# Banded attention in blocks of 64 queries, two units a sequence instead of three

**Profiler page.** How to read it: one execution, slowest core, us unless ns; L and a number is a source line. 1 busy time by engine, 2 the same in 40 slices (tenths; PEclk the granted TensorE clock), 3 DMA queues, 4 the chain that set the end, 5 groups by cost and what they waited for, 6 DMA issues and landing times. The chain is left out here.

```text
span 5099.8 us, 96336 instructions
## 1 busy us (share of the span) xinstructions
PE 4178.3 (82%) x29234; PEld 2827.8 (55%) x29234; DVE 3519.5 (69%) x9009; ACT 3015.9 (59%) x6398; POOL 2369.8 (46%) x1619
## 2 busy tenths in 40 slices
PE   6888788887888879879986886998898856767898
PEld 5777555554777646536643553663565444543574
DVE  6999677776999868738854885884686552642573
ACT  6888687885888756627744774763566312312453
POOL 5999411111999766527721223761675041060130
PEclk8999999997999989989997998999999967868999
DMA  4000288884000000000002440000000223222000
GB/s 172 0 0 0 70 295 277 289 274 138 0 0 0 0 14 0 0 18 1 0 5 67 101 103 14 0 0 12 7 0 4 80 33 78 80 40 74 13 1 22
DMA packets 213226, 291.17 MB, mean 57 GB/s; under 512 B 31942, under 2 KB 134556, under 8 KB 210204
## 3 DMA queue, kind: packets, MB, share of 16 engines
q1 hardware_dynamic: 200732, 278.25, 17.2%
q0 software_dynamic: 12288, 10.49, 1.4%
HBM read 141.35 MB, written 147.33 MB: 57 GB/s over the span
## 5 line engine op out<-in xcount | busy, mean ns | idle before, releaser
L2358 POOL TENSOR_TENSOR l0b_S<-l0b_sim 128x1024 f32<-128x1024 f32 x256 | 479.6, 1912 | 128.0 <-ACT l0b_sim L2422 110.6
L2358 POOL TENSOR_TENSOR l0a_S<-l0a_sim 128x1024 f32<-128x1024 f32 x256 | 479.9, 1915 | 71.6 <-ACT l0a_sim L2422 56.9
L2391 PE MATMUL l0b_WT<-ident,l0b_w 128*128 128x128 f32 x2048 | 271.8, 290 | 69.6 <-DVE l0b_w L2497 63.0
L2391 PE MATMUL l0a_WT<-ident,l0a_w 128*128 128x128 f32 x2048 | 269.9, 288 | 70.5 <-DVE l0a_w L2497 63.5
L2440 ACT ACTIVATE l0b_SG<-l0b_S 128x1024 f32<-128x1024 f32 x256 | 263.4, 1029 | 91.7 <-DVE l0b_w L2497 81.3
L2440 ACT ACTIVATE l0a_SG<-l0a_S 128x1024 f32<-128x1024 f32 x256 | 263.4, 1029 | 89.6 <-DVE l0a_w L2497 79.1
L2497 DVE SCALAR_TENSOR_TENSOR l0b_w<-l0b_S,l0b_best,l0b_SG 128x1024 f32<-128x1024 f32 x256 | 308.4, 1275 | 10.2 <-issue 6.4
L2497 DVE SCALAR_TENSOR_TENSOR l0a_w<-l0a_S,l0a_best,l0a_SG 128x1024 f32<-128x1024 f32 x256 | 308.5, 1275 | 9.7 <-issue 5.8
L2391 PEld LDWEIGHTS l0b_WT<-ident,l0b_w 128*128 128x128 f32 x2048 | 243.6, 149 | 92.8 <-DVE l0b_w L2497 92.1
L2391 PEld LDWEIGHTS l0a_WT<-ident,l0a_w 128*128 128x128 f32 x2048 | 240.5, 148 | 94.9 <-DVE l0a_w L2497 94.2
L853 ACT ACTIVATE l0att_XS<-l0att_XP 128x768 f32<-128x768 f32 x256 | 224.3, 876 | 78.3 <-PE l0att_XP L694 74.0
(11 more groups left out here) (655 smaller groups left out, 12138.6 us busy)
## 6 DMA issues: line engine op xcount, KB each, us to landing
shifted_rows<-l0att_XS SPq DMA_DIRECT2D x256, 384.0 KB, 3.2
l0att_BD<-shifted_rows SPq DMA_DIRECT2D x256, 256.0 KB, 3.5
expert_sums<-nothing SPq DMA_DIRECT2D x32, 528.0 KB, 15.2
strip_rows<-l1att_part SPq DMA_DIRECT2D x256, 64.0 KB
l1att_strips<-strip_rows SPq DMA_DIRECT2D x32, 512.0 KB
l2ac_back<-expert_sums SPq DMA_DIRECT2D x32, 256.0 KB, 4.1
l2bc_back<-expert_sums SPq DMA_DIRECT2D x32, 256.0 KB, 4.2
enter_raw<-L_attn_w SPq DMA_DIRECT2D x4, 512.0 KB, 6.9
```

Of the source, the lines that this page charges most:

```text
L2358: pool.tensor_tensor(S[:, h, :].rearrange("p (a c) -> p a c", a=NK), a, c, ALU.add).then_inc(sm["summed"], 1)
L2391: o = pe.matmul(WT[:, n // 4, (n % 4) * P:(n % 4 + 1) * P], w[:, h % W_RING, n * P:(n + 1) * P], ident[:, :], start=h == 0 and n % 4 == 0, ...
```

**Old kernel.**

| what | value |
|---|---|
| time before, median of 3 runs (lowest, highest) | 5092.4 us (5082.98, 5092.76) |
| profiled execution, own time | 5101.57 us |
| its span | 5099.8 us |
| PE / DVE / ACT / POOL busy, share of the span | 82% / 69% / 59% / 46% |
| four stretches of banded attention begin at | 1787, 2240, 3112, 3565 us, about 360 us each |
| copies of the values of a phase (L1680), 16, first and last start | 1830.9 and 2124.1 us: 19.55 us a sequence |

**Computes.**

```python
def local_attention(q, k, v):                 # WINDOW = 64
    bq = q.reshape(b, h, w, WINDOW, d) * QK_SCALE
    bk, bv = (look_around(bk), look_around(bv))   # the block before, then the own block: 128 keys
    sim = jnp.einsum('bhwid,bhwjd->bhwij', bq, bk)
    mask = (i < j) | (i > j + WINDOW) | (j == -1)
    sim = jnp.where(mask, -jnp.finfo(sim.dtype).max, sim)
    attn = jax.nn.softmax(sim, axis=-1)
    return jnp.einsum('bhwij,bhwjd->bhwid', attn, bv)
# around it: h = shift_token(x); q, k, v = split(h @ wqkv); q, k = l2norm(q) * qs, l2norm(k) * ks
# q, k = rotary_xpos(q, k); x = x + local_attention(q, k, v) @ wo
```

**Change tried.** Each half of a sequence becomes one unit of 8 heads by 128 queries by 128 keys. Within a unit the two blocks of 64 queries have their own 128 keys (block before, own block), so scores are matmuls of 64 queries by 128 keys, and value products are matmuls of 64 query columns. Key block zero is a zeroed column range of KT, masked by an extra matmul with `none`. The value rows of shifted blocks are put in VX by two SyncE transfers a sequence. The maxima are two instructions a unit, and the order on every engine is new: norms come early in a sequence, values last. ScalarE no longer copies queries; VectorE does, besides the ETb copies.

```diff
-        QKT = ph.sb("QKT", [P, 2, 4, L])
-        E0, E1 = ph.sb("E0", [P, NH, P]), ph.sb("E1", [P, NH, L])
+        QT, KT = ph.sb("QT", [P, 4, L]), ph.sb("KT", [P, 4, 64 + L])
+        E0, E1 = ph.sb("E0", [P, NH, P]), ph.sb("E1", [P, NH, P])
+        VX = ph.sb("VX", [P, 2, 2, NH, HD])
...
+                def move_values(n, par):              # SyncE
+                    sp.wait_ge(sm["v_copied"], n + 1)
+                    if not (isinstance(n, int) and n < 2):
+                        sp.wait_ge(sm["valued"], 2 * n - 2)
+                    sp.dma_start(VX[64:P, par, :, :, :], V[0:64, par, :, :, :]).then_inc(sm["v_moved"], 16)
+                    sp.dma_start(VX[0:64, par, 1, :, :], V[64:P, par, 0, :, :]).then_inc(sm["v_moved"], 16)
...
                 def score(n, u):
...
-                        pe.matmul(S[:, b, 0:heads * w], identb[:, :], m, start=True, stop=False, skip_group_check=True)
-                    for g in range(heads):
+                        pe.matmul(S[:, b, :], twice[64 * b:64 * b + 64, :], mask[64 * b:64 * b + 64, :, :], start=True, stop=False,
+                                  skip_group_check=True)
+                    if u == 0:
                         for b in range(2):
                             rows = slice(64 * b, 64 * b + 64)
-                            last = pe.matmul(S[:, b, g * w:(g + 1) * w], QKT[rows, 0, base + g, t * P:(t + 1) * P],
-                                             QKT[rows, 1, base + g, t * 64:t * 64 + w], start=False, stop=True,
-                                             skip_group_check=True)
+                            before = S[0:64, b, :].rearrange("p (g k) -> p g k", g=4)[:, :, 0:64]
+                            pe.matmul(before, twice[rows, 0:64], none[rows, :, :], start=False, stop=False, skip_group_check=True)
+                    for g in range(4):
+                        for half in range(2):
+                            at = u * P + 64 * half
+                            for b in range(2):
+                                rows, out = slice(64 * b, 64 * b + 64), slice(64 * half, 64 * half + 64)
+                                last = pe.matmul(S[out, b, g * P:(g + 1) * P], QT[rows, g, at:at + 64], KT[rows, g, at:at + P],
+                                                 start=False, stop=True, skip_group_check=True)
...
                 def attend(n, par, u, at):
-                    pe.wait_ge(sm["v_copied"], n + 1)
...
+                    if u == 0:
+                        pe.wait_ge(sm["v_moved"], 32 * (n + 1))
...
-                    for g in range(4 if u == 0 else 2):
-                        pair = g if u == 0 else 2 * (u - 1) + g
-                        for c in range(1 if u == 0 else 2):
+                    for g in range(4):
+                        for half in range(2):
+                            own = (VX, V)[half][:, par, u, :, :]
                             for k in range(2):
-                                last = pe.matmul(OV[64 * k:64 * k + 64, min(u, 1), pair * P:(pair + 1) * P],
-                                                 V[:, par, c, 2 * pair + k, :], ET[:, g if u == 0 else 2 * g + c, :],
-                                                 start=c == 0, stop=u == 0 or c == 1)
+                                to = g * P + 64 * half
+                                last = pe.matmul(OV[64 * k:64 * k + 64, u, to:to + 64], own[:, 2 * g + k, :],
+                                                 (ETa, ETb)[k][:, g, 64 * half:64 * half + 64], start=True, stop=True)
...
                 def sequence(n, par):                 # TensorE, after the change
                     pe.wait_ge(sm["copied0"], use(n, 0))
                     pe.wait_ge(sm["copied1"], use(n, 0))
                     score(n, 1)
+                    turn_unit(n, 0, use(n, 0))
                     if not last_one(n):
                         pe.wait_ge(sm["v_copied"], n + 1)
                         project(n + 1, 1 - par, 1)
+                    attend(n, par, 0, use(n, 0))
+                    if not last_one(n):
+                        turn_qk(n + 1, 0, use(n, 1))
                     if not first(n):
+                        output(n - 1, 1 - par)
+                    if not last_one(n):
+                        pe.wait_ge(sm["copied0"], use(n, 1) + 1)
+                        pe.wait_ge(sm["copied1"], use(n, 1) + 1)
+                        score(n + 1, 0)
                         pe.wait_ge(sm["squared"], 2 * n + 4)
                         project(n + 2, par, 0)
+                    turn_unit(n, 1, use(n, 2))
+                    attend(n, par, 1, use(n, 2))
                     if not last_one(n):
+                        turn_qk(n + 1, 1, use(n, 3))
                         values(n + 1, 1 - par)
```

More of the change, by code:

```diff
@@ L89, in constants @@
     out["causal"] = np.where(kk <= q, 0.0, -1e30).astype(f)
-    out["band"] = np.where((kk <= q) & (kk >= q - 64), 0.0, -1e30).astype(f)
+    r = np.arange(P)[:, None] % 64
+    key = np.arange(P)[None, :]
+    out["band"] = np.where((key >= r) & (key <= r + 64), 0.0, -1e30).astype(f)
     def rope8(inv):
@@ L1378, in window_attention @@
         qs = ph.sb("qs", [P, 2, 2, HD])
-        band = ph.sb("band", [P, 2, L])
-        identb = ph.sb("identb", [P, P], BF)
-        mask0, mask1 = ph.sb("mask0", [P, 4, P], BF), ph.sb("mask1", [P, 2, 192], BF)
+        band = ph.sb("band", [P, P])
+        twice = ph.sb("twice", [P, P], BF)
+        mask, none = ph.sb("mask", [P, 4, P], BF), ph.sb("none", [P, 4, 64], BF)
         back = ph.sb("back", [P, 1])
@@ L1393, in window_attention @@
         names = ("loaded cleared tables back_set staged qk_made v_made squared m_made ssummed clipped logged inverted "
-                 "doubled halved refined rotated qk_ready v_copied scored maxed exped turned0 turned1 copied0 "
+                 "doubled halved refined rotated qk_ready v_copied v_moved scored maxed exped turned0 turned1 copied0 "
                  "copied1 valued recips weighed kept0 kept1 final added").split()
@@ L1399, in window_attention @@
         flat = (lambda ap: ap.rearrange("p w (h c) -> p w h c", c=HD))
+        E = (E0, E1)
         def first(n):
@@ L1407, in use @@
         def use(n, k):
-            if last_one(n) and k > 2:
+            if last_one(n) and k > 1:
                 k -= 1
-            return 1 + 5 * n + k
-        def used(n):
-            return 2 if first(n) else 1 + 5 * n
+            return 2 + 4 * n + k
         def sequences(engine, body):
@@ L1433, in _ @@
                 load(sp, qs[:, :, :, :], W["qk_scale_rows"], sm["loaded"])
-                load(sp, band[:, :, :], A["band"], sm["loaded"])
+                load(sp, band[:, :], A["band"], sm["loaded"])
+                def move_values(n, par):
[4 more added lines that the diff above has]
+                    sp.dma_start(VX[0:64, par, 1, :, :], V[64:P, par, 0, :, :]).then_inc(sm["v_moved"], 16)
+                sp.wait_ge(sm["cleared"], 2)
+                move_values(0, 0)
+                move_values(1, 1)
+                with sp.Fori(0, (NB - 2) // 2) as i:
+                    for s in range(2):
+                        move_values(2 * i + 2 + s, s)
             @block.gpsimd
@@ L1438, in _ @@
                 pool.memset(xs[:, :, :], 0.0).then_inc(sm["cleared"], 1)
-                pool.memset(E1[:, :, :], 0.0).then_inc(sm["cleared"], 1)
+                pool.memset(VX[0:64, :, 0, :, :], 0.0).then_inc(sm["cleared"], 1)
+                pool.memset(KT[:, :, 0:64], 0.0).then_inc(sm["cleared"], 1)
                 pool.memset(back[:, :], 10.0 * float(np.log(2.0))).then_inc(sm["back_set"], 1)
-                pool.tensor_copy(identb[:, :], ident[:, :]).then_inc(sm["tables"], 1)
+                pool.tensor_tensor(twice[:, 0:64], ident[:, 0:64], ident[:, 64:P], ALU.add).then_inc(sm["tables"], 1)
+                pool.tensor_tensor(twice[:, 64:P], ident[:, 0:64], ident[:, 64:P], ALU.add).then_inc(sm["tables"], 1)
+                pool.memset(none[:, :, :], -1e30).then_inc(sm["tables"], 1)
                 pool.wait_ge(sm["loaded"], loads)
-                pool.wait_ge(sm["cleared"], 2)
+                pool.wait_ge(sm["cleared"], 3)
                 for g in range(4):
-                    pool.tensor_copy(mask0[:, g, :], band[:, 0, 0:P]).then_inc(sm["tables"], 1)
-                for g in range(2):
-                    pool.tensor_copy(mask1[:, g, :], band[:, 1, 64:L]).then_inc(sm["tables"], 1)
+                    pool.tensor_copy(mask[:, g, :], band[:, :]).then_inc(sm["tables"], 1)
                 for t in range(2):
@@ L1469, in weigh @@
                 def weigh(n, u):
[L1470 to L1475, removed]
+                    pool.wait_ge(sm["recips"], 2 * n + u + 1)
+                    share = rec[:, 8 * u:8 * u + 8].rearrange("p (h o) -> p h o", o=1).broadcast_to([P, NH, P])
+                    pool.tensor_tensor(E[u][:, :, :], E[u][:, :, :], share, ALU.mult).then_inc(sm["weighed"], 1)
```

(170 more changed lines are left out.)

13 lines of the change are left out of this document (3 added, 10 removed).

**After the run.** The edit saved 0.94% of the run time.

| | before | after |
|---|---|---|
| time, median of 5 (lowest, highest) | 5084.59 us (5082.98, 5092.76) | 5038.62 us (5030.35, 5052.06) |
| profiled execution, own time | 5101.57 us | 5034.27 us |
| its span | 5099.8 us | 5032.4 us |

The ratio is 0.9906, 95% interval [0.9887, 0.9926]: the kernel became faster by 46 us (38 to 57). The median of 5092.4 us given before the prediction is that of the first three of the same five runs of the kernel before.

A forecast was written before the change was run, and what follows sets the result against it. TensorE's stream was taken to bound the loop: middle 17.5 us plus 0.6 us stall made 18.1 us, 1.45 us less per sequence, 93 us over 16 sequences and 4 phases. Forecast 5000 us, range 4930 to 5080.

The forecast's parts named there:

- a saving of 1.45 us in each of 64 sequences: Banded attention loop: 18.1 us a sequence instead of 19.55, times 16 sequences and 4 phases, 93 us.
- TensorE's work would fall from 19.55 us a sequence to 15.9 to 19.4 us, middle 17.5.: TensorE in the banded loop: one turning fewer, scores and values from smaller tiles; the range depends on how tiles run.
- The stated sum: TensorE's projections, values, output, turnings, scores and value products per sequence after the change, given as 15.9 to 19.4 us.
- four turnings: TensorE per sequence: five turnings cost 4.8 us; two units instead of three remove one of eight blocks, about 0.97 us.
- TensorE's own stream sets the loop, before and after.: Steady loop of banded attention: TensorE, busy 176.64 of 180 us before, sets the 19.55 us per sequence.
- VectorE stays at 15.3 to 15.9 us a sequence.: VectorE in the banded loop: it loses one copy and gains one, so its work stays at 15.3 to 15.9 us.
- The transfer of 384 KB to a second copy of the values stalls TensorE by 0.6 us a sequence.: New transfer of values to VX: 384 KB landed in 3.2 us elsewhere; 0.6 us of stall added per sequence.
- 4.7 us of other work to hide the transfer: After the values' copy, a unit's score, a turning and a projection were to hide the VX transfer, some 4.7 us.
- A pace set by the weight loads: Value products on TensorE: 3.4 us a sequence if weight loads hold the pace, 1.7 if column time counts; no separate chance.

**Why the prediction was right in direction and off by half.**

The measured outcome is 46 us (0.9%) faster, 5039 us; forecast were 5000 us, 92 us faster, from a saving of 1.45 us in each of 64 sequences. The main cause of the smaller gain is that the loop hardly became shorter, 19.31 us a sequence instead of the forecast 18.1: where TensorE had set the pace, two rings of hand-overs between engines, one through a blocked VectorE instruction and one through a transfer, each hold it at 19.2 to 19.3 us.

- *TensorE's work would fall from 19.55 us a sequence to 15.9 to 19.4 us, middle 17.5.* Its busy time fell from 19.2 to 16.5 us, in the lower half of that range. The 32 score instructions with 64x64 tiles took 1.10 us, the time of four tiles at once, and a pair of value products started every 0.06 us. The stated sum doesn't come out of its terms, though: 3.6 + 1.7 + 1.7 for projections, values and output, 3.8 for four turnings, 1.7 to 3.4 each for scores and value products make 14.2 to 17.6 us. The 1.7 us more have no named term; the matmuls that put the mask into the scores, which the terms leave out, take 0.7 us of them.
- *TensorE's own stream sets the loop, before and after.* Here the prediction failed. It was so before (176.64 of 180 us busy). After the change TensorE stood idle 2.8 of 19.31 us, and the loop was set by rings through several engines.
- *VectorE stays at 15.3 to 15.9 us a sequence.* It rose to 159.79 / 180 x 19.31 = 17.1 us. The copies came out as counted; what was missed is the clip, a small instruction that raises 16 sums of squares to at least 1e-24. The new order puts it early in GpSimd's 2.36 us addition, and it ends only when that ends: 1.62 us on average, where it was 0.50. In the kernel before the clip already took 0.33 to 0.64 us beside other small instructions of 0.17 us; the prediction did not ask what it waited for.
- *The transfer of 384 KB to a second copy of the values stalls TensorE by 0.6 us a sequence.* 0.9 us is seen. That the sizes are close is partly luck: the prediction counted on 4.7 us of other work to hide the transfer, only 3.0 us did, and the 0.6 us were worked out from neither. And this wait and the clip's ring lie beside each other, so they do not add.

That two stalls hold the loop, each at nearly the same length, is shown by removing them. With the clip made a reduction, which is not blocked, the kernel took 5041 us; without the transfer 5040 us; with both 4986 us and 18.5 us a sequence, against 5039 us as changed. With the clip replaced and the products that need no transfer put first, a kernel with the same result, it took 4996 us. With the transfer in place and the clip blocked, the new order of the products alone left it at 5035 us. As changed, the four loops gave only 13 us in all; with both stalls gone they gave 64, still less than the 93 us that the forecast took from them.

The rest comes from the ends of the four phases, which the forecast had not priced separately: together 10 us less before the first copy of the values and 21 us less behind the last one, where the third unit trailed. The forecast had the right side, but its 92 us were to come from the loop, and most of the 46 us came from the ends. That the time lies well within the stated 4930 to 5080 us is therefore partly luck: the 13 us of the loops alone would have brought the forecast's 5092 us only to 5079.

For the clip, the Trainium skill, page "SBUF — State Buffer", section "Who interferes with whom", says that a VectorE `tensor_scalar` that enters a mode using both its ports, and a GpSimd instruction, exclude each other for the whole instruction, and that `tensor_reduce` never contends on this chip. The trace agrees: the clip as TENSOR_SCALAR ended within 0.04 us of GpSimd's instruction, and as TENSOR_REDUCE it took 0.19 us in the middle of one. That the ports are the reason is the page's statement; the runs show the two durations.

**What to carry to other kernels.**

When one engine's work is cut by a seventh, don't price the loop by that engine alone: follow one whole round through the waits of all engines, since a ring of hand-overs can be next in line at almost the old length. Two stalls that hide each other show as two edits that are each worth nothing; try them together before dropping either. And when a reordering moves a small VectorE instruction beside a long GpSimd one, look at its duration against its twins': 0.5 us for 16 elements where others take 0.17 is a warning, and another instruction form can free it, though it pays only once nothing else holds the loop.

**What the runs showed of the hardware.**

- A TENSOR_SCALAR of 16 elements a partition took 0.17 to 0.18 us with GpSimd idle or in the last 0.1 us of its instruction, and up to 2.08 us when it started early in a TENSOR_TENSOR of GpSimd; it then ended 0.03 to 0.04 us behind GpSimd's instruction. A TENSOR_REDUCE of 32 elements in its place took 0.185 to 0.189 us in all 66 cases of one layer, in the middle of GpSimd's instruction too.
- 32 f32 matmul instructions with 64x64 tiles and 128 columns took 1.10 us; pairs with 128x64 tiles and 64 columns started 0.06 us apart, where pairs with twice the columns started 0.11 us apart. A pace set by the weight loads would not have fallen with the columns.
- The two transfers of 256 and 128 KB between partitions landed in 3.1 and 3.0 us, and with the issue of the second the consumer started 3.86 us after the producer's end.
